# Four layers on one core: the order ahead of the attention steps, with the first values ahead of the ninth weight piece and the eleventh gather behind the first normalising

## Chip, cores and metric

One core of one Trainium2 chip. The metric is the device time of one execution in microseconds; the time of a kernel is the median of its runs.

## What is computed

x is 8 batches of 128 tokens with 512 features, float32. Four layers each add their output to it:

```python
x = x + L0(x)   # x W0^T + 2 * low-rank experts, the two best of 8 per token, softmax weights
x = x + L1(x)   # x W1^T + 0.5 * (x A[labeler]) B^T
x = x + L2(x)   # attention: 32 query heads, 8 key heads of 128, RMS norm and rotation of q and k,
                # 512 cached keys in pages (masked by length) and 128 new ones, softmax, Wo
x = x + L3(x)   # x W3^T + b + 2 * (x A[adapter]) B[adapter]
```

## The kernel before

Every engine has its own program, written out by hand; semaphores join them. Every float32 product is three matmuls (`matmul3`) of a rounded high part, copied by ACT, and a low part, subtracted by DVE or POOL.

**The slots.** L0 and L1 run in eight slots, one for each batch, k = 0 to 7 (`slot` on ACT and PE, `slot_step` on DVE). In slot k PE routes and multiplies for L0 of the next batch and does L1 of the batch before; x of L1 is transposed on PE, split by ACT `high_x1` (L963) and DVE `low_x1` (L1332), and multiplied from there (L78 to L80, PP). `low_yT`/`high_yT` (L1345, L978) split the transposed result, which SP stores to `x_parts` (`store_x`).

**The steps.** L2 runs as 64 steps, one for each key head and batch. Step 0 is prepared inside slots 6 and 7 and in what follows them in `beginning` of each engine; steps 1 to 62 come from `over_steps`, the last in `ending`. For each step, one step ahead: PE projects q and k, v (`q_project`, `kv_project`); DVE multiplies by the rotation tables (`q_rope_mults`, `k_rope_mults`, L1069), which POOL makes in `make_tables` (L703); POOL adds them (`k_rope_sums`, `q_rope_sums`, L578 and L579) and finds the norms (`norms`, L595 and L598); DVE normalises the new K (`k_norm`, L1090), PE transposes it (`kn_transpose`, L1478) and Q (`q_transpose`, L1470); ACT and DVE split both (`qT`, `knT`) and the cached K (`kT`, L807 and L1095). ACT's `kv` (L797, L798) copies the new V and sums squares of K, `q_squares` (L789) those of Q. In the step: PE scores each of four heads (`score`), DVE masks and finds the maximum (`mask_max`, L1114), ACT takes exp (L831), DVE the inverse sum, POOL scales (`normalise`, L603). One step later PE transposes the probabilities (L1508) and multiplies by V, two steps later it projects (`o_project`).

**Pages.** Cached K and V of one key head are fetched in eight chunks of all pages, one chunk a step, ten steps ahead (LEAD = 10): POOL issues an indirect DMA into a buffer (`gather_chunk`, L570), SP stores the buffer to `kT_pages` and `v_pages` (`store_chunk`, L386), and each step loads its batch's part from there (`load_kT` L400, `load_v` L409). The first eight gathers take turns in two buffers (`chunk` and KR); from the ninth on (index 8) there is only `chunk`, so each gather waits until the one before is stored:

```python
if not j.fixed:
    wait_apart(pool, chunk_stored[at], 32 * (count - 1), passed)
else:
    ge(pool, chunk_stored[at], 32 * (count - 1))
```

**Weights.** A head group's weights come in eight pieces of 128 x 640 (`load_piece`, L364), all through one buffer, Wraw; ACT makes the high part (`w_high_part`, L826), POOL the low part (`split_piece`, L162), and the buffer is free. The first group's pieces are loaded apart (`load_first_piece`), the last two through Wraw too. The ninth piece, index NPIECE = 8, is the first of the second group, AHEAD = 9 the index of the tenth.

**What sets the order.** Each engine does its instructions in the order written, and a wait holds all behind it. The same holds for the DMAs of SP's queue: a load whose semaphore isn't there holds every later load and store. In POOL's `step` the gather of ten steps ahead comes first, then the split of a piece, K and Q sums, norms, and the four scalings.

Of the kernel before, what the change touches and what calls it, by code (L numbers as in the profile page):

```python
# [36 lines left out]
NPIECE = 8  # L37
# [15 lines left out]
ON_DVE = 3  # L53
# [3 lines left out]
LEAD = 10  # L57
# [148 lines left out]
def program(nc, sem, v):  # L206
# [51 lines left out]
    AHEAD = NPIECE + 1  # L258
# [100 lines left out]
    with nc.Block() as block:  # L359
        @block.sync  # L360
        def _(sp):
# [94 lines left out]
            def beginning():  # L456
# [34 lines left out]
                for k in range(B - 2):  # L491
                    if k == 4:
                        sp.wait_ge(mask_made, 1)
                        sp.dma_start(mask_rows, mask[0:B, 0, 0:L]).then_inc(mask_stored, 16)
                    if k == 5:
                        sp.wait_ge(first_split, NPIECE - ON_DVE)
                        load_piece(NPIECE)
                    for s in range(2 * k - 2, 2 * k):
                        if 0 < k < 5:
                            store_chunk(Step(0, s))  # L500
                    store_x(k)
                    if k == 0:
                        load_rows(4)
                    if k == 1:
                        load_xT(7)
                    if k == 3:
                        load_first_piece(7)
                    if k in (3, 4):
                        load_x(Step(0, k - 3))
                    if k == 4:  # L510
                        load_kT(Step(0, 0))
                        load_kT(Step(0, 1))
                        load_v(Step(0, 0))
                        sp.wait_ge(mask_stored, 16)
                        load_mask(Step(0, 0))
                        load_mask(Step(0, 1))
                        store_chunk(Step(0, NCH))
                load_x(Step(0, 2))
                store_chunk(Step(0, NCH + 1))
                sp.wait_ge(w_split, 1)  # L520
                load_piece(AHEAD)
                store_chunk(Step(0, LEAD))
                store_x(B - 2)
                load_v(Step(0, 1))
                load_kT(Step(0, 2))
# [1 line left out]
                load_piece(AHEAD + 1)  # L527
                load_x(Step(0, 3))
                store_x(B - 1)
                load_mask(Step(0, 2))  # L530

            beginning()
# [19 lines left out]
        def _(pool):  # L552
# [167 lines left out]
            def beginning():  # L720
                iota(tokno[:, 0:1], [[0, 1]], 1)
                iota(enum, [[0, B], [1, E]], 0)
                iota(batch_no, [[1, B]], 0)
                iota(batch_in_side, [[0, B * R1 // P], [1, P // R1]], 0)
                iota(keyno, [[1, L]], 0)
                pool.memset(ident[:, :], 0.0).then_inc(zeros, 1)
                pool.wait_ge(zeros, 1)
                pool.affine_select(out=ident[:, :], in_=ident[:, :], compare_op=ALU.not_equal, fill=1.0, base=0,
                                   pattern=[[-1, P]], channel_multiplier=1).then_inc(zeros, 1)
                find_selections()  # L730
                pool.wait_ge(gated, 2)
                split_adapters(0)
                for i in range(KC + 1, 2 * KC + 1):
                    low_part_of(i)
                split_b1()
                pool.memset(neg_half[:, :], -0.5)
                pool.memset(mask[:, :, L:NK], 0.0)
                list_rows()
                find_angles()
                for i in range(6):  # L740
                    if i % 3 == 0:
                        gather_chunk(Step(0, i // 3 * 2))
                        gather_chunk(Step(0, i // 3 * 2 + 1))
                    if i >= ON_DVE:
                        split_first_piece(i)
                split_adapters(1)
                make_masks()
                gather_chunk(Step(0, 4))
                gather_chunk(Step(0, 5))
                split_first_piece(6)  # L750
                make_tables()
                gather_chunk(Step(0, 8))
                split_first_piece(7)
                k_rope_sums(Step(0, 0))
                q_rope_sums(Step(0, 0))
                norms(Step(0, 0))
                gather_chunk(Step(0, NCH + 1))
                split_piece(NPIECE, 1)
                gather_chunk(Step(0, LEAD))
                split_piece(AHEAD, 2)  # L760
                k_rope_sums(Step(0, 1))
                q_rope_sums(Step(0, 1))
                norms(Step(0, 1))
                for h in range(REP):
                    normalise(Step(0, 0), h)

            beginning()
            over_steps(pool, step)
# [16 lines left out]
        def _(act):  # L785
# [199 lines left out]
            def slot(k):  # L985
# [5 lines left out]
                if k + 2 < B:  # L991
                    high_x(k + 2)
                if k == 7:
                    q_squares(Step(0, 0))
                if k + 1 < B:
                    second_weight(k + 1)
# [8 lines left out]
                if k == 0:  # L1005
                    for i in range(KC + 1, 2 * KC + 1):
                        high_part(i)
                elif k == 7:
                    kT(Step(0, 0))
                elif k in (2, 3):  # L1010
                    for i in range(3):
                        high_first_piece(3 * k - 6 + i)
                elif k in (4, 6):
                    high_first_piece(6 if k == 4 else 7)
                if k == 6:
                    kv(Step(0, 0))
                if k == 7:
                    qT(Step(0, 0))
                    knT(Step(0, 0))
                    act.wait_ge(base_done, B)  # L1020
                    w_high_part(NPIECE, 1)

            def beginning():
                act.dma_start(x_raw[0], v["xT"][:, 0, :, :].rearrange("p c t -> p (c t)")).then_inc(xT_in[0], 16)
# [15 lines left out]
                high_x1(B - 1)  # L1040
                exp(first, 0)
                high_low(B - 1)
                exp(first, 1)
                act.wait_ge(x_stored, 32 * (B - 2))
                kT(second)
                high_yT(B - 2)
                w_high_part(AHEAD, 2)
                kv(second)
                exp(first, 2)
                q_squares(second)  # L1050
# [12 lines left out]
        def _(dve):  # L1063
# [288 lines left out]
            def slot_step(k):  # L1352
# [5 lines left out]
                if k + 2 < B:  # L1358
                    low_x(k + 2)
                if k == 7:  # L1360
                    q_rope_mults(Step(0, 0))
                if k + 1 < B:
                    gate(k + 1)
# [1 line left out]
                    low_low(k - 1)  # L1365
                if k > 1:
                    low_yT(k - 2)
                if k == 7:
                    kT(Step(0, 0))
                add(k)  # L1370
                if k > 0:
                    add1(k - 1)
                if 3 <= k < 3 + ON_DVE:
                    low_first_piece(k - 3)
                if k == 6:
                    dve.wait_ge(tabs_done, 8)
                    k_rope_mults(Step(0, 0))
                if k == 7:
                    qT(Step(0, 0))
                    k_norm(Step(0, 0))  # L1380
                    knT(Step(0, 0))

            def beginning():
# [19 lines left out]
                mask_max(first, 1)  # L1403
                negative_max(first, 1)
                low_low(B - 1)
                kT(second)
                low_yT(B - 2)
                k_rope_mults(second)
                mask_max(first, 2)
# [3 lines left out]
                mask_max(first, 3)  # L1413
                negative_max(first, 3)
                inverse(first, 1)
                inverse(first, 2)
                k_norm(second)
                add1(B - 1)
# [453 lines left out]
```

## Time and profile before

| | us |
|---|---|
| median of 3 runs | 1226.5 |
| lowest, highest | 1225.52, 1227.15 |
| the profiled execution's own time | 1227.87 |
| its span | 1226.2 |
| PE busy | 1206.2 (98%) |
| DVE busy | 892.2 (73%) |
| ACT busy | 749.4 (61%) |
| POOL busy | 730.1 (60%) |
| granted TensorE clock, mean | 0.998 |

The span is the profiled window of the core; the time of that execution lies 1.7 us above it. The three runs span 1.6 us. Lines in the profile (L1332) are those of the kernel before; where an operation is recorded by a helper (`matmul3`), all share its lines, L78 to L80, and the written tile tells them apart.

### The profile page before, as it was taken

The numbers are of one execution on the slowest core, as the hardware profiler recorded it, in microseconds if no ns is written. First come the engines' busy times: TensorE is split into PE (matmuls) and PEld (weight loads), VectorE is DVE, ScalarE is ACT, GpSimd is POOL, SyncE is SP. The second block draws the span as 40 slices with busy tenths as digits, with TensorE's granted clock in tenths as the row PEclk, the third lists the DMA queues.
The fourth block names the chain that finished last, engine by engine and source line by source line (L and its number), as shares of the span: only waits on it lengthen the run. The fifth ranks groups of instructions, "written<-read, shape, count | busy, mean of one in ns | idle before, by whom it ended". The sixth has DMA issues, their size and how long they took to land.

```text
span 1226.2 us, 28250 instructions
## 1 busy us (share of the span) xinstructions
PE 1206.2 (98%) x7132; PEld 1053.3 (86%) x7132; DVE 892.2 (73%) x2228; ACT 749.4 (61%) x2012; POOL 730.1 (60%) x901
## 2 busy tenths in 40 slices
PE   8997999999999999999999999999999999999998
PEld 6876888888888888888888888888888888888887
DVE  5654877777777777777777777777777777777753
ACT  3524666666676666676666676666676666676631
POOL 4784656656666656666666666666666666663521
PEclk9999999999999999999999999999999999999999
DMA  6677755445554445554455454445555555553101
GB/s 209 227 283 237 212 166 144 139 150 167 153 165 140 143 149 167 152 167 137 143 153 167 152 163 139 146 152 166 153 157 143 142 156 162 157 154 74 40 17 52
DMA packets 235709, 186.77 MB, mean 152 GB/s; under 512 B 142362, under 2 KB 185122, under 8 KB 235682
## 3 DMA queue, kind: packets, MB, share of 16 engines
q1 hardware_dynamic: 225026, 148.68, 42.3%
q0 software_dynamic: 10080, 36.70, 8.7%
q10 hardware_dynamic: 576, 1.05, 0.2%
q8 instruction: 14, 0.23, 0.1%
q14 instruction: 13, 0.11, 0.0%
HBM read 143.39 MB, written 43.00 MB: 152 GB/s over the span
## 4 chain that ended last, share of the span: by engine, by line
PE 89%; POOL 3%; DMA 2%; SPq 2%; DVE 1%; issue 1%; ACT 0%; ACTq 0%; POOLq 0%; DVEq 0%
PE SP L78 12%; PE SP L79 12%; PE SP L80 12%; PE PP L1508 11%; PE MB L78 7%; PE MB L80 7%; PE MB L79 7%; PE MA L78 6%; PE MA L80 6%; PE MA L79 6%; PE SP L1470 2%; DMA chunk<-in_kv_chunks,chunk_rows 1%; POOL WL L162 1%; PE MB L1478 1%; DMA Wraw<-in_W 0%
## 5 line engine op out<-in xcount | busy, mean ns | idle before, releaser
L842 ACT ACTIVATE PH<-PP 128x512 fp32r<-128x512 f32 x320 | 190.3, 596 | 239.7 <-PE MA L80 173.8
L603 POOL TENSOR_SCALAR S<-S,rinv 128x640 f32<-128x640 f32 x256 | 204.5, 799 | 199.0 <-DVE rinv L1129 198.2
L1114 DVE CUSTOM_DVE_ANT_0 S<-SP,mask 128x640 f32<-128x640 f32 x256 | 209.7, 819 | 74.2 <-PE SP L80 66.4
L1133 DVE TENSOR_TENSOR PL<-PP,PH 128x512 fp32r<-128x512 f32 x320 | 218.8, 684 | 41.0 <-ACT PH L842 40.9
L831 ACT ACTIVATE S<-S,nbias,rstd 128x640 f32<-128x640 f32 x256 | 234.7, 917 | 9.5 <-DVE nbias L1123 9.4
L1508 PEld LDWEIGHTS PP<-ident,S 128*128 128x128 f32 x1280 | 155.7, 141 | 35.2 <-DVE PL L1133 0.8
L1508 PE MATMUL PP<-ident,S 128*128 128x128 f32 x1280 | 181.3, 272 | 0.6 <-DVE PL L1133 0.6
L78 PE MATMUL SP<-KTP,QTP 128*128 128x320 f32 x512 | 169.9, 332 | 1.0 <-DVE QTP L1100 0.6
L79 PE MATMUL SP<-KTP,QTP 128*128 128x320 f32 x512 | 158.4, 309 | 0.0
L80 PE MATMUL SP<-KTP,QTP 128*128 128x320 f32 x512 | 158.0, 309 | 0.0
L78 PE MATMUL MA<-PH,VH 128*128 128x512 f32 x320 | 141.7, 443 | 0.4 <-DVE PL L1133 0.3
L578 POOL TENSOR_TENSOR roped<-rt 128x64 f32<-128x64 f32 (+1 forms) x128 | 68.0, 531 | 121.9 <-DVE rt L1069 121.8
L80 PE MATMUL MA<-PH,VL 128*128 128x512 f32 x320 | 126.2, 394 | 0.0
L79 PE MATMUL MA<-PL,VH 128*128 128x512 f32 x320 | 126.0, 394 | 0.0
L570 POOL DMA_INDIRECT chunk<-in_kv_chunks,rows x56 | 84.1, 1503 | 56.0 <-POOL rows L564 56.0
L78 PE MATMUL SP<-WH,X 128*128 (+1 forms) x272 | 113.1, 416 | 0.0
L79 PE MATMUL SP<-WL,X 128*128 (+1 forms) x272 | 107.9, 397 | 0.0
L80 PE MATMUL SP<-WH,X 128*128 (+1 forms) x272 | 107.6, 396 | 0.0
L162 POOL TENSOR_TENSOR WL<-Wraw,WH 128x640 f32 (+1 forms) x63 | 99.0, 1571 | 14.4 <-ACT WH L826 7.8
L78 PEld LDWEIGHTS SP<-KTP,QTP 128*128 128x128 f32 x512 | 96.8, 189 | 8.9 <-DVE mx L1114 1.8
L79 PEld LDWEIGHTS SP<-KTP,QTP 128*128 128x128 f32 x512 | 97.0, 189 | 5.7
L80 PE MATMUL MB<-WH,OL 128*128 (+1 forms) x256 | 101.4, 396 | 0.0
(212 smaller groups left out, 2924.6 us busy)
## 6 DMA issues: line engine op xcount, KB each, us to landing
X<-x_parts SPq DMA_DIRECT2D x64, 512.0 KB, 4.2
Wraw<-in_W SPq DMA_DIRECT2D x63, 320.0 KB, 3.3
kT_pages<-chunk SPq DMA_DIRECT2D x66, 256.0 KB, 2.5
v_pages<-chunk SPq DMA_DIRECT2D x66, 256.0 KB, 2.8
KR<-kT_pages SPq DMA_DIRECT2D x64, 256.0 KB, 5.3
VR<-v_pages SPq DMA_DIRECT2D x64, 256.0 KB, 2.9
mask<-mask_rows SPq DMA_DIRECT2D x64, 128.0 KB, 3.2
x_parts<-KTP SPq DMA_DIRECT2D x12, 256.0 KB, 3.0
```

What stands on the lines that cost most here:

```text
L78: pe.matmul(out, lhs[0], rhs[0], start=start, stop=False)
L79: pe.matmul(out, lhs[0], rhs[1], start=False, stop=False)
L80: return pe.matmul(out, lhs[1], rhs[0], start=False, stop=stop)
L162: return nc.gpsimd.tensor_tensor(lo, src, f32(hi), ALU.subtract)
L570: pool.indirect_dma_start(bounce[at], None, v["kv_chunks"], bass.IndirectOffsetOnAxis(ap=column, axis=0))\
L578: pool.tensor_tensor(o[:, :, 0:H], a[:, :, 0:H], b[:, :, H:D], ALU.subtract)
L603: pool.tensor_scalar(S[:, j.half, h, :], S[:, j.half, h, :], rinv[:, j.half, h:h + 1], 1.0, ALU.mult, ALU.mult).then_inc(probs, 1)
L831: act.activation(s, s, ACT.Exp, bias=nbias[:, j.half, h:h + 1], scale=rstd[:, j.half, h:h + 1], accum_out=rsum[:, j.half, h:h + 1]).then_i ...
L842: act.activation(P_parts(t)[0], pT_banks[t % 2], ACT.Copy).then_inc(p_high, 1)
L1114: dve.tensor_tensor_reduce(out=halves(S[:, j.half, h, :]), in0=halves(score_bank)[:, :, 0:NK // 2], in1=halves(mask[:, j.half, :]), scale=1.0,
L1133: dve.tensor_tensor(P_parts(t)[1], pT_banks[t % 2], f32(P_parts(t)[0]), ALU.subtract).then_inc(p_split, 1)
L1508: last = pe.transpose(pT_banks[t % 2][:, h * T:(h + 1) * T], S[:, j.half, h, t * P:(t + 1) * P], ident[:, :])
```

## The change

Only the program ahead of `over_steps` changes, on SP, POOL, ACT and DVE; PE's stays. No operation is added or removed.

```diff
@@ SP, beginning @@
-                    if k == 5:
-                        sp.wait_ge(first_split, NPIECE - ON_DVE)
-                        load_piece(NPIECE)
...
                     if k == 4:
                         load_kT(Step(0, 0))
-                        load_kT(Step(0, 1))
                         load_v(Step(0, 0))
                         sp.wait_ge(mask_stored, 16)
                         load_mask(Step(0, 0))
+                        sp.wait_ge(first_split, NPIECE - ON_DVE)
+                        load_piece(NPIECE)
+                        load_kT(Step(0, 1))
                         load_mask(Step(0, 1))
                         store_chunk(Step(0, NCH))
+                sp.wait_ge(w_split, 1)
+                load_piece(AHEAD)
                 load_x(Step(0, 2))
                 store_chunk(Step(0, NCH + 1))
-                sp.wait_ge(w_split, 1)
-                load_piece(AHEAD)
-                store_chunk(Step(0, LEAD))
                 store_x(B - 2)
...
                 store_x(B - 1)
+                store_chunk(Step(0, LEAD))
                 load_mask(Step(0, 2))
@@ POOL, beginning @@
                 norms(Step(0, 0))
+                split_piece(NPIECE, 1)
                 gather_chunk(Step(0, NCH + 1))
-                split_piece(NPIECE, 1)
-                gather_chunk(Step(0, LEAD))
                 split_piece(AHEAD, 2)
...
                     normalise(Step(0, 0), h)
+                gather_chunk(Step(0, LEAD))
@@ ACT, slot and beginning @@
                 if k == 7:
+                    kv(Step(0, 0))
                     q_squares(Step(0, 0))
...
-                elif k == 7:
-                    kT(Step(0, 0))
...
-                if k == 6:
-                    kv(Step(0, 0))
                 if k == 7:
                     qT(Step(0, 0))
-                    knT(Step(0, 0))
+                    kT(Step(0, 0))
                     act.wait_ge(base_done, B)
                     w_high_part(NPIECE, 1)
+                    knT(Step(0, 0))
...
                 high_low(B - 1)
+                w_high_part(AHEAD, 2)
                 exp(first, 1)
...
                 high_yT(B - 2)
-                w_high_part(AHEAD, 2)
                 kv(second)
@@ DVE, slot_step and beginning @@
                 if k == 7:
+                    dve.wait_ge(tabs_done, 8)
+                    k_rope_mults(Step(0, 0))
                     q_rope_mults(Step(0, 0))
...
+                add(k)
                 if k == 7:
-                    kT(Step(0, 0))
-                add(k)
+                    k_norm(Step(0, 0))
...
-                if k == 6:
-                    dve.wait_ge(tabs_done, 8)
-                    k_rope_mults(Step(0, 0))
                 if k == 7:
                     qT(Step(0, 0))
-                    k_norm(Step(0, 0))
+                    kT(Step(0, 0))
                     knT(Step(0, 0))
...
                 low_low(B - 1)
-                kT(second)
                 low_yT(B - 2)
...
                 inverse(first, 1)
+                kT(second)
                 inverse(first, 2)
```

SP's queue around the ninth piece (`Wraw<-in_W`; KR, VR and mask are the loads of K, V and mask, `kT_pages` and `v_pages` the stores of a chunk). Before:

```order
L400 DMA KR<-kT_pages 128x16x32 x2
L409 DMA VR<-v_pages 128x4x128
L378 DMA mask<-mask_rows 128x512 x2
L386 DMA kT_pages<-chunk 128x512
L386 DMA v_pages<-chunk 128x512
L364 DMA Wraw<-in_W 128x640
L441 DMA x_parts<-KTP 128x512 x2
```

And with the change:

```order
L400 DMA KR<-kT_pages 128x16x32
L409 DMA VR<-v_pages 128x4x128
L378 DMA mask<-mask_rows 128x512
L364 DMA Wraw<-in_W 128x640
L400 DMA KR<-kT_pages 128x16x32
L378 DMA mask<-mask_rows 128x512
L386 DMA kT_pages<-chunk 128x512
L386 DMA v_pages<-chunk 128x512
L441 DMA x_parts<-KTP 128x512 x2
```

The piece now goes ahead of the second K load, the second mask and the stores of the ninth chunk.

ACT behind the last slots' work (`WH<-Wraw` are the ninth and tenth piece, `KTP<-KR` the cached K, `KTP<-MB` the new K, `QTP<-PP1` the last x of L1, S the exps, `VH<-PP1` the copy of y). Before:

```order
L807 ACTIVATE KTP<-KR 128x512
L811 ACTIVATE QTP<-SP1 128x512
L815 ACTIVATE KTP<-MB 128x128
L826 ACTIVATE WH<-Wraw 128x640
L963 ACTIVATE QTP<-PP1 128x512
L831 ACTIVATE S,rsum<-S,nbias,rstd 128x640
L970 ACTIVATE OH<-PP0,select 128x128
L831 ACTIVATE S,rsum<-S,nbias,rstd 128x640
L807 ACTIVATE KTP<-KR 128x512
L978 ACTIVATE VH<-PP1 128x512
L826 ACTIVATE WH<-Wraw 128x640
L797 ACTIVATE VR<-MB 128x128
```

And with the change:

```order
L810 ACTIVATE QTP<-SP1 128x512
L806 ACTIVATE KTP<-KR 128x512
L825 ACTIVATE WH<-Wraw 128x640
L814 ACTIVATE KTP<-MB 128x128
L962 ACTIVATE QTP<-PP1 128x512
L830 ACTIVATE S,rsum<-S,nbias,rstd 128x640
L969 ACTIVATE OH<-PP0,select 128x128
L825 ACTIVATE WH<-Wraw 128x640
L830 ACTIVATE S,rsum<-S,nbias,rstd 128x640
L806 ACTIVATE KTP<-KR 128x512
L977 ACTIVATE VH<-PP1 128x512
L796 ACTIVATE VR<-MB 128x128
```

The ninth piece stands ahead of the new K, the tenth ahead of the second exp. POOL from the norms of step 0 to step 1 (`chunk<-in_kv_chunks` is a gather, WL a piece's low part, `S<-S,rinv` the scalings). Before:

```order
L598 TENSOR_TENSOR rstd<-var,neg_half 128x5
L570 DMA chunk<-in_kv_chunks,chunk_rows 128x1024
L162 TENSOR_TENSOR WL<-Wraw,WH 128x640
L570 DMA chunk<-in_kv_chunks,chunk_rows 128x1024
L162 TENSOR_TENSOR WL<-Wraw,WH 128x640
...
L603 TENSOR_SCALAR S<-S,rinv 128x640 x4
L570 DMA chunk<-in_kv_chunks,chunk_rows 128x1024
L162 TENSOR_TENSOR WL<-Wraw,WH 128x640
```

And with the change:

```order
L597 TENSOR_TENSOR rstd<-var,neg_half 128x5
L162 TENSOR_TENSOR WL<-Wraw,WH 128x640
L569 DMA chunk<-in_kv_chunks,chunk_rows 128x1024
L162 TENSOR_TENSOR WL<-Wraw,WH 128x640
...
L602 TENSOR_SCALAR S<-S,rinv 128x640 x4
L569 DMA chunk<-in_kv_chunks,chunk_rows 128x1024 x2
L162 TENSOR_TENSOR WL<-Wraw,WH 128x640
```

The eleventh gather now stands directly ahead of the twelfth, which is the first of step 1.

## Rows read from the trace of the kernel before

**Rows 1.** Waits of PE, 85 to 140 us: us in total, times, longest.

```profile
PE PP L78 <- DVE QTP L1332: 5.2, 2, 3.1
PE MB L1478 <- DVE knew L1090: 2.3, 2, 1.9
```

**Rows 2.** Two stretches: us, busy per engine, granted clock, DMA share, GB/s.

```profile
108.00:113.00 5.00, 5.00 (x29) 4.96 (x30) 1.87 (x7) 1.48 (x4) 0.26 (x1) 0.66 0.55 186
140.00:1190.00 1050.00, 1048.30 (x6256) 920.76 (x6255) 800.30 (x1991) 683.97 (x1855) 638.99 (x795) 1.00 0.49 144
```

**Rows 3.** SP's DMA issues, 40 to 142 us: start, us held, DMA, count.

```profile
91.03 4.30 SPq L400 DMA_DIRECT2D KR<-kT_pages  x2
95.44 2.80 SPq L409 DMA_DIRECT2D VR<-v_pages  x1
...
100.25 0.47 SPq L364 DMA_DIRECT2D Wraw<-in_W  x1
...
110.25 0.33 SPq L386 DMA_DIRECT2D kT_pages<-chunk  x1
110.62 0.43 SPq L386 DMA_DIRECT2D v_pages<-chunk  x1
111.10 0.46 SPq L364 DMA_DIRECT2D Wraw<-in_W  x1
117.55 0.33 SPq L386 DMA_DIRECT2D kT_pages<-chunk  x1
```

**Rows 4.** DMA issues of 88.8 to 103 us: count, KB, us to landing.

```profile
KR<-kT_pages SPq DMA_DIRECT2D x2, 256.0 KB, 8.1
Wraw<-in_W SPq DMA_DIRECT2D x1, 320.0 KB, 5.6
...
VR<-v_pages SPq DMA_DIRECT2D x1, 256.0 KB, 5.2
...
v_pages<-chunk SPq DMA_DIRECT2D x1, 256.0 KB, 5.3
chunk<-in_kv_chunks,chunk_rows POOLq DMA_INDIRECT x1, 8.1
```

**Rows 5.** Timeline of ACT: start, us, line, operation, count [idle before, releaser].

```profile
112.90 0.92 ACT L831 ACTIVATE S<-S,nbias,rstd 128x640 f32<-128x640 f32 x1 [2.40 <-DVE nbias L1123]
...
114.34 0.58 ACT L978 ACTIVATE VH<-PP 128x512 fp32r<-128x512 f32 x1
115.81 0.74 ACT L826 ACTIVATE WH<-Wraw 128x640 fp32r<-128x640 f32 x1 [0.89 <-DMA Wraw<-in_W]
```

**Rows 6.** Timeline of DVE, 115 to 120 us.

```profile
115.08 0.68 DVE L1345 TENSOR_TENSOR VL<-PP,VH 128x512 fp32r<-128x512 f32 x1
...
116.08 0.82 DVE L1114 CUSTOM_DVE_ANT_0 S<-SP,mask 128x640 f32<-128x640 f32 x1
...
118.13 1.27 DVE L1069 TENSOR_TENSOR rt<-SP,tabs 128x512 f32<-128x512 f32 x2
```

**Rows 7.** Timeline of POOL, 91 to 127 us.

```profile
91.48 1.55 POOL L162 TENSOR_TENSOR WL<-Wraw,WH 128x640 fp32r<-128x640 f32 x1
...
95.46 1.21 POOL L598 TENSOR_TENSOR rstd<-var,neg_half 128x5 f32<-128x5 f32 x1
105.33 1.06 POOL L570 DMA_INDIRECT chunk<-in_kv_chunks,chunk_rows  x1 [8.66 <-DMA v_pages<-chunk]
...
113.58 0.96 POOL L570 DMA_INDIRECT chunk<-in_kv_chunks,chunk_rows  x1 [5.32 <-DMA v_pages<-chunk]
116.63 1.56 POOL L162 TENSOR_TENSOR WL<-Wraw,WH 128x640 fp32r<-128x640 f32 x1 [2.10 <-ACT WH L826]
...
122.58 3.12 POOL L603 TENSOR_SCALAR S<-S,rinv 128x640 f32<-128x640 f32 x4
125.87 1.10 POOL L570 DMA_INDIRECT chunk<-in_kv_chunks,chunk_rows  x1 [0.17 <-issue]
```

**Rows 8.** Timeline of PE: the transpose of the third new K.

```profile
137.36 0.27 PE L1478 MATMUL MB<-ident,knew 128*128 128x128 f32 x1
```

## The prediction

> **What bounds the kernel now.** I read first who waited for whom on PE, then PE's busy time and clock by stretch, then the timelines of SP, ACT, DVE and POOL between 90 and 137 us. From 140 to 1190 us PE is busy for 1048.30 of 1050.00 us at full clock [rows 2]: once the sequence of 64 steps runs, the time is PE's own work, and a delay or a gain ahead of it is carried to the end unchanged. What the change can touch is PE's idle time ahead of the steps. Between 85 and 140 us these are two waits for the low part of a transposed x, 5.2 us together, the longest 3.1, and two for the new K rows, 2.3 [rows 1]; the rest is small. On top of that the granted clock averaged 0.66 from 108 to 113 us, with PE busy all the time [rows 2], which is some 3.4 us at half (1.2 of 2.4 GHz): 5.0 x 0.34 = 1.7 us lost. So some 9 or 10 us is all there is, and only what comes through to the first steps counts.
>
> The longest wait is the ninth piece of weights (index 8). SP issues it only at 100.25, behind both K loads, the values, two masks and a chunk's stores [rows 3]; it takes 5.6 us to land [rows 4], and ACT's copy of it stands in front of the x that PE wants.
>
> **The change, part by part.** No engine gets more or less work; PE's order is untouched. I work along one chain, on the profiled execution's clock.
>
> 1. *Tables.* K's rope products on DVE and the ACT reader of K and V move from the end of the seventh slot into the eighth, behind the transposed x. They waited for POOL's tables, and with them the x; the first of the two x waits, 5.2 - 3.1 = 2.1 us [rows 1], goes. The norms on POOL keep their place behind the eighth piece's low part and end at 96.7 (95.46 + 1.21 [rows 7]); PE reaches the first K transpose about then or a microsecond later, and the K row, now made ahead of DVE's other work, is ready. So 2.1 of x and 1.9 of K row go here, but not at the end, since what follows is late for another reason.
>
> 2. *Ninth piece.* It is issued behind one K load, the values and one mask, and not before the eighth piece's low part is made (91.48 + 1.55 = 93.0 [rows 7]). SP was held for 3.8 us at the second K load (4.30 for both, 0.39 of it the first) and for 2.80 at the values [rows 3]. With the second K load behind, I take the values as held for the same 2.8 from 91.5, the mask 0.5, so issue by 95.2; 5.0 to land, between 4.7 (next piece, step 3) and 5.6 [rows 4], gives 100.2. Ends: issue at 93.0, the K load not in the way, a mask and 4.7: 98.3. Everything in front as slow as before (values landed at 95.44 + 5.2 = 100.6 [rows 3, 4], then a mask and the piece): 102.5. The taken value lies between, and its neighbour row is the piece itself. ACT now does this piece ahead of the new K's copy, so the first score's second half starts at about 101.5, against 103.4 before; PE waits there 2 to 3 us.
>
> The rows show the K loads landing 8.1 us after issue at the median, the first thus at about 99, and the ninth gather, issued at the same time, after 8.1 too [rows 3, 4]. The Trainium skill ("DMA: Bandwidth & Descriptors", queues, rings and completion order) says that descriptors start in ring order and that the semaphore write lands only after every earlier write of that DMA engine. By that rule the piece can't signal before those two, which speaks against the early end: it would land at 99 at best, and the gain at that end would be 0.7 us less. The trace agrees so far as the two K loads, issued in that order, landed in it.
>
> 3. *Tenth piece* (index 9). It no longer waits on SP for the tenth gather's chunk, only for POOL's low part of the ninth: 0.65 for ACT's copy (0.74 in its row, the next one starts 0.1 before its end), 0.1, 1.55 for the low part [rows 5, 7], 0.1 on SP, then 4.7 to land (111.10 to 115.81 [rows 3, 5]; 5.6 at worst). 100.2 + 7.1 = 107.3, against 115.8. But ACT now takes it ahead of the second exp. What hangs behind: 0.65 for the piece, 2.0 from that exp's start to the end of the copy of y (112.90 to 114.92 [rows 5]), 0.1, then on DVE 1.85 to the third maximum's end (115.08 to 116.93 [rows 6]; the second K low part, moved away, stood ahead of it), 0.1, 1.25 for the second head group's rope products. Together 6.0: these end at 113.3, against 119.4 (118.13 + 1.27) before. PE waits about 2 us for the third maximum ahead of the last score, again for the late piece.
>
> The moved K low part (0.7 us on DVE) now fills a wait for POOL's norms and costs nothing; its reader is a microsecond later still.
>
> 4. *Normalising.* From the end of the rope products to the end of the fourth normalising took 125.70 - 119.40 = 6.3 us [rows 6, 7] (sums, norms, four scalings without a gap). It now ends at 119.6, 6.1 us earlier. Were this all, the kernel would gain 6 us.
>
> 5. *Eleventh gather* (index 10). It stood ahead of the tenth piece's split and was issued at 113.58; now it goes behind the fourth normalising, at 119.8. The twelfth (index 11) is the first thing POOL does in the first step, and it must wait until the eleventh chunk is stored, since both use one buffer. Before, that store was issued at 117.55 and long done, so the twelfth went at 125.87 with only the usual 0.17 ahead [rows 3, 7]. Now: 4.5 to land (between 113.58 to 117.55 and 105.33 to 110.25 [rows 3, 7]), 0.4 for the first of two stores, 3.0 from the second's issue to the next gather (110.62 to 113.58): the twelfth starts at 127.6. Queued behind it on POOL are its own 1.1, the low part 1.55, K sums 0.6, and what took 122.58 - 119.40 = 3.2 before [rows 6, 7], Q sums and norms, the norms being 1.6 of it (1.21 and the small one ahead); then 0.3 for the K row. Q is rotated at 132.4 and PE can transpose the third K at 134.15. PE did that at 137.36 [rows 8]. Without that wait of POOL, PE would be there 6.1 us early, at 131.3; so it stands 2.8 us, most of it ahead of the rotated Q.
>
> 6. *SP's order.* The x of batch 6, the second values and third K load are no longer behind the eleventh chunk; they are wanted in the first step and later, and go out earlier than before. The third mask now follows the eleventh chunk's stores, at about 125, and is wanted in the second step. Nothing.
>
> Sum: 137.36 - 134.15 = 3.2 us earlier, and PE-bound from there. Clock: the slow stretch lies inside what the chain replaces, so its 1.7 us are not counted again. The profiled execution took 1227.87 us (span 1226.2), 1.4 above the median of 1226.5; the same 3.2 off the median gives **1223.3**.
>
> Between ends: the ninth piece 1.9 early or 2.3 late, the tenth 0.9 late, the gather loop 0.5 early, or 6.2 late if gather and store land as they did around 95 us (8.1 and 5.3 [rows 4] instead of 4.5 and some 2.7). I take little of that last end, since SP stands at that very store then and issues nothing else. A measurement can tell about 0.2% from no change, 2.5 us.
>
> **Rivals.**
>
> *A, the pieces come early.* With only one K load in front and the DMA queues emptier from 100 us on, the ninth piece lands at 98.3 and the tenth takes 3.5 instead of 4.7, which no row here shows. Then the chain is 1.9 + 1.2 = 3.1 shorter: 6.3 us faster, 1220.2. For it: SP's queue carries a K load less ahead of the piece. Against: the landings of 8.1 [rows 4]. Chance 0.15.
>
> *B, the clock falls again.* It averaged 0.66 right behind PE's waits of 1.9 and 3.1 [rows 1, 2]. The change leaves PE waits of 2 to 3 us at 99, 2 at 110 and 2.8 in all at 130 to 134. At the first two a slower PE is hidden in the chain above; at the last it is not and costs the same 1.7 us: 1.5 us faster, 1225.0. The Trainium skill ("TensorE: Matmul & The Clock Gate", Part 1) says that throttled is the default state and activity releases it, which is for B; against it, the x wait of 2.1 us was followed by no slow stretch: the trace agrees with the page for the two waits close together and not for this one. Chance 0.15.
>
> *C, slower: the ninth piece is late after all.* It now stands in front of the new K's copy, and the tenth in front of the second exp. If the ninth lands as late as before, 105.8, because the first K load, the values and the gather take the queues anyway, all from step 2 on moves by 5.6, and a tenth piece that takes the 5.6 us of such a queue adds 0.9: 6.5 - 3.2 = 3.3 us slower, 1229.8. It decides at 100.2 + 3.2 = 103.4: a ninth piece that lands later is a loss. This is also the case in which the change doesn't do what it says, as the piece would be issued earlier and land no sooner. For it: landing times of 8.1 in that stretch [rows 4]. Against: 256 KB of K, a mask and two stores of a chunk are no longer ahead of it. Chance 0.10.
>
> **How the numbers follow.** Forecast 0.60, A 0.15, B 0.15, C 0.10. The forecast's own gain, 1.0 to 5.0 us over most of its ends, is over 2.5 us in 0.43, less in 0.15, and in 0.02 (every landing crowded) a loss. Faster: 0.43 + A 0.15 = 0.58. No difference: 0.15 + B 0.15 + 0.02 of C = 0.32. Slower: 0.02 + 0.08 of C = 0.10. The range takes in A's nearer half, from 1220.5, and goes up to 1227.0, half a microsecond past no change; C and the crowded end lie outside.
>
> **What would show it.** The piece's DMA issue at about 95 and ACT's copy of it at about 100; no x wait at 92; the waits of PE for the third maximum at 110 to 112; POOL's twelfth gather with an idle of 7 to 8 us in front of it that a store of the chunk ends; PE waiting some 2 us for the rotated Q at 130. Wrong if: POOL has no such idle (then the gain is 6), the ninth piece lands after 103.4, or PE's clock is low beyond 130 us.

## The result, and the profile after

| | before | after |
|---|---|---|
| median, us | 1226.66 | 1229.22 |
| lowest to highest of 12 runs | 1224.45 to 1229.05 | 1226.15 to 1231.47 |
| profiled execution | 1227.87 | 1228.88 |
| its span | 1226.2 | 1227.3 |
| PE busy in it | 1206.2 | 1209.5 |
| granted clock, mean | 0.998 | 0.996 |

Ratio 1.0019, 95% interval 1.0011 to 1.0026: the change costs 0.19%, some 2.5 us. It was forecast to gain 3.2. That is just inside the 0.2% taken as no change, but on the other side of it, and 2.2 us above the range. (Medians of before differ by up to 0.6 us between the sets of runs below; each experiment's ratio is against the runs of before taken beside it.)

The waits of PE from 85 to 140 us, after:

```profile
PE SP L1466 <- POOL roped L578: 2.6, 1, 2.6
PE MB L1474 <- DVE knew L1087: 1.8, 2, 1.1
PE SP L78 <- DVE KTP L1102: 1.4, 1, 1.4
PE SP L78 <- issue: 0.7, 1, 0.7
```

Both x waits of [rows 1] are gone, and so is 0.5 us of the waits for the new K row. In their place stand 1.4 for the new K's low part (behind the ninth piece), 0.7 just ahead of it, and 2.6 for the rotated Q. With the small ones the waits fell from 8.9 to 7.0 us, yet PE's busy time rose by 3.3 us, although PE does the same work. The windows of PE say why (length, busy of PE, PEld, DVE, ACT, POOL, granted clock, DMA share, GB/s):

```profile
103.00:109.00 6.00, 6.00 (x28) 5.89 (x27) 1.92 (x6) 2.12 (x4) 2.48 (x2) 0.50 0.92 336
136.00:137.00 1.00, 0.15 (x1) 0.15 (x1) 1.00 (x2) 0.00 (x0) 1.00 (x2) 0.81 0.51 209
137.00:140.00 3.00, 3.00 (x8) 2.42 (x9) 1.41 (x5) 0.28 (x1) 2.15 (x4) 0.50 0.70 196
140.00:1190.00 1050.00, 1048.30 (x6256) 921.14 (x6256) 799.79 (x1990) 684.59 (x1855) 637.00 (x794) 1.00 0.50 144
```

The clock is at its lower level (1.2 GHz) for 6 us from 103, as PE gets to work behind the waits of 0.7 and 1.4 us, and again for 3 us from 137, behind those of 2.6 and 1.1. Before there was one such stretch [rows 2]. From 140 us on nothing differs: 1048.30 busy at full clock in both.

The chain, row by row. SP's issues (start, us held, DMA):

```profile
91.71 3.42 SPq L409 DMA_DIRECT2D VR<-v_pages  x1
...
96.04 0.42 SPq L364 DMA_DIRECT2D Wraw<-in_W  x1
...
102.68 0.34 SPq L364 DMA_DIRECT2D Wraw<-in_W  x1
...
126.52 0.44 SPq L386 DMA_DIRECT2D v_pages<-chunk  x1
```

ACT:

```profile
100.27 0.74 ACT L825 ACTIVATE WH<-Wraw 128x640 fp32r<-128x640 f32 x1 [1.66 <-DMA Wraw<-in_W]
...
106.76 0.74 ACT L825 ACTIVATE WH<-Wraw 128x640 fp32r<-128x640 f32 x1 [0.64 <-DMA Wraw<-in_W]
109.19 0.92 ACT L830 ACTIVATE S<-S,nbias,rstd 128x640 f32<-128x640 f32 x1 [1.69 <-DVE nbias L1120]
```

DVE:

```profile
107.47 0.82 DVE L1111 CUSTOM_DVE_ANT_0 S<-SP,mask 128x640 f32<-128x640 f32 x1 [3.93 <-PE SP L80]
...
108.33 0.82 DVE L1120 SCALAR_TENSOR_TENSOR nbias<-mx,rstd 128x1 f32<-128x1 f32 x1
...
113.17 1.29 DVE L1066 TENSOR_TENSOR rt<-SP,tabs 128x512 f32<-128x512 f32 x2
...
135.94 0.85 DVE L1087 TENSOR_SCALAR knew<-roped,rstd 128x128 f32<-128x128 f32 x1 [2.81 <-POOL rstd L597]
```

POOL:

```profile
107.59 1.54 POOL L162 TENSOR_TENSOR WL<-Wraw,WH 128x640 fp32r<-128x640 f32 x1 [1.79 <-ACT WH L825]
...
117.98 3.12 POOL L602 TENSOR_SCALAR S<-S,rinv 128x640 f32<-128x640 f32 x4
121.28 1.10 POOL L569 DMA_INDIRECT chunk<-in_kv_chunks,chunk_rows  x1 [0.18 <-issue]
129.88 0.94 POOL L569 DMA_INDIRECT chunk<-in_kv_chunks,chunk_rows  x1 [7.51 <-DMA v_pages<-chunk]
...
135.92 2.43 POOL L602 TENSOR_SCALAR S<-S,rinv 128x640 f32<-128x640 f32 x3
```

PE:

```profile
134.39 0.66 PE L1466 MATMUL SP<-ident,roped 128*128 128x128 f32 x4 [2.59 <-POOL roped L578]
...
136.85 0.48 PE L1474 MATMUL MB<-ident,knew 128*128 128x128 f32 x1 [1.11 <-DVE knew L1087]
```

Every station of the forecast is there, in its order: the pieces early, the fourth normalising done 4.6 us earlier than before (121.10 against 125.70), and then POOL's 7.51 us in front of the twelfth gather, ended by the store of the chunk. The third K transpose stands at 136.85, still 0.5 us ahead of [rows 8] and 2.7 behind the forecast. The 3 us at half clock behind it turn that into a loss: 0.5 - 1.5 = 1.0 slower, where the spans differ by 1.1 (from this transpose to the end it is 1090.45 us, before 1088.84). A low clock beyond 130 us is one of the signs that the prediction named for being wrong.

### The profile page after: what moved, and what is told of

It is laid out like the page before. It is cut to its first block, busy times and chain, and to the rows that moved or that the text cites. A ratio compares the mean times of both kernels' runs of the same rounds, so it can differ in the third digit from the quotient of the medians.

```text
span 1227.3 us, 28250 instructions
## 1 busy us (share of the span) xinstructions
PE 1209.5 (99%) x7132; PEld 1056.8 (86%) x7132; DVE 894.4 (73%) x2228; ACT 750.0 (61%) x2012; POOL 729.5 (59%) x901
## 4 chain that ended last, share of the span: by engine, by line
PE 89%; POOL 4%; DMA 2%; issue 2%; SPq 1%; DVE 1%; ACT 0%; ACTq 0%; POOLq 0%; DVEq 0%
PE SP L78 12%; PE SP L79 12%; PE SP L80 12%; PE PP L1504 11%; PE MB L80 7%; PE MB L78 7%; PE MB L79 7%; PE MA L78 6%; PE MA L80 6%; PE MA L79 6%; PE SP L1466 2%; POOL WL L162 1%; PE MB L1474 1%; DMA KR<-in_kv_chunks,chunk_rows 0%; DMA tabs<-in_W 0%
## 5 line engine op out<-in xcount | busy, mean ns | idle before, releaser
L78 PE MATMUL MB<-WH,OH 128*128 (+1 forms) x256 | 101.4, 396 | 0.0
```

The costliest lines, as they stand in the source:

```text
L78: pe.matmul(out, lhs[0], rhs[0], start=start, stop=False)
```

## The experiments

The line numbers of variants shift by one or more; the operations tell the rows apart.

### The eleventh gather: undone, and alone

e1 is the kernel after with the gather ahead of K's sums instead of behind the fourth normalising, and its stores one place earlier in SP's queue:

```diff
@@ POOL, beginning @@
                 split_piece(AHEAD, 2)
+                gather_chunk(Step(0, LEAD))
                 k_rope_sums(Step(0, 1))
...
                     normalise(Step(0, 0), h)
-                gather_chunk(Step(0, LEAD))
@@ SP, beginning @@
+                store_chunk(Step(0, LEAD))
                 store_x(B - 1)
-                store_chunk(Step(0, LEAD))
```

> The changed kernel with one thing different: the eleventh gather is issued behind the tenth piece's low part and ahead of the K sums of step 1 (its chunk is stored ahead of the last x), instead of behind the fourth normalising. Theory (the twelfth gather's wait for that store holds POOL for 7.5 us, PE then waits 2.6 us for the rotated Q and 1.1 for the K row, and the clock falls to half behind these waits, 1.7 us): all 5.4 us come back against the changed kernel, so about 1223.8, some 2.5 to 3 us faster than before; POOL has no idle over 1 us ahead of the twelfth gather and the clock from 130 to 145 us is 1.00. Rival (the slow stretch from 103 to 109 us is what costs, and the gather's wait is covered): within 1 us of the changed kernel.

Measured: 1224.32, ratio 0.998 (0.9971 to 0.9989). POOL's eleventh and twelfth gather, then two windows of PE:

```profile
113.52 0.95 POOL L569 DMA_INDIRECT chunk<-in_kv_chunks,chunk_rows  x1 [3.83 <-DMA v_pages<-chunk]
...
124.62 1.10 POOL L569 DMA_INDIRECT chunk<-in_kv_chunks,chunk_rows  x1 [2.97 <-DMA v_pages<-chunk]
```

```profile
103.00:108.00 5.00, 5.00 (x22) 4.76 (x21) 0.86 (x3) 2.06 (x4) 1.16 (x2) 0.50 1.03 366
...
133.00:138.00 5.00, 5.00 (x28) 4.21 (x27) 3.56 (x10) 3.61 (x8) 3.65 (x5) 1.00 0.45 142
```

One moved gather makes the loss a gain: 4.9 us between the medians. The twelfth gather goes 5.3 us earlier, PE has no wait for Q, and with the wait the second slow stretch has gone. The first is untouched. One part was not as expected: the twelfth gather was to wait for under 1 us and still waits 2.97 for the store.

e2 puts gather and store at their exact places of before, ahead of the tenth piece's low part:

```diff
@@ POOL, beginning @@
                 gather_chunk(Step(0, NCH + 1))
+                gather_chunk(Step(0, LEAD))
                 split_piece(AHEAD, 2)
...
                     normalise(Step(0, 0), h)
-                gather_chunk(Step(0, LEAD))
@@ SP, beginning @@
+                store_chunk(Step(0, LEAD))
                 store_x(B - 2)
...
                 store_x(B - 1)
-                store_chunk(Step(0, LEAD))
```

> The changed kernel with the eleventh gather and its store put back to their exact places of before: ahead of the tenth piece's low part on POOL, ahead of the seventh x on SP. Theory: the wait in step 1 goes (3.7 us of PE waits and 1.7 of clock), but POOL's low part of the tenth piece now stands behind a gather that waits for the tenth chunk's store until about 112.7, so K and Q sums end 1.3 us later, and SP holds the third K load until about 117.5, which may cost ACT up to 1.5 us: 2.6 to 4.1 us faster than the changed kernel, 1225 to 1226.6. Rival (that the place is free either way): the same time as the changed kernel, 1229.

Measured: 1226.5, ratio 1.0 (0.9991 to 1.0009). POOL:

```profile
113.98 0.93 POOL L569 DMA_INDIRECT chunk<-in_kv_chunks,chunk_rows  x1 [8.96 <-DMA v_pages<-chunk]
```

The gather waits 8.96 us for the tenth chunk's store, and holds the low part of the tenth piece and all sums behind it: the early pieces bring nothing. So the gather did have to leave this place; it was moved too far.

e3 is the kernel before with the gather and its store late and nothing else changed:

```diff
@@ kernel before, POOL and SP, beginning @@
                 split_piece(NPIECE, 1)
-                gather_chunk(Step(0, LEAD))
...
                     normalise(Step(0, 0), h)
+                gather_chunk(Step(0, LEAD))
...
                 load_piece(AHEAD)
-                store_chunk(Step(0, LEAD))
...
                 store_x(B - 1)
+                store_chunk(Step(0, LEAD))
```

> The kernel before with only the eleventh gather moved behind the fourth normalising and its store moved to the place of the change. Theory: the fourth normalising ends at 125.7, the twelfth gather can start only 8.6 us later, PE transposes the third K 15.8 us after the normalising instead of 11.7: 4.1 us slower, and 1.7 more if the clock falls again behind PE's waits: 1230.7 to 1232.5. Rival (the gather is covered by other work): 1226.7.

Measured: 1231.67, ratio 1.0042 (1.0029 to 1.0056). POOL and PE:

```profile
133.88 0.95 POOL L570 DMA_INDIRECT chunk<-in_kv_chunks,chunk_rows  x1 [7.37 <-DMA v_pages<-chunk]
```

```profile
138.39 0.90 PE L1470 MATMUL SP<-ident,roped 128*128 128x128 f32 x3 [2.46 <-POOL roped L579]
```

The loop's idle (7.37) and PE's wait (2.46) are those of the kernel after, and the clock behind it averages 0.66 from 138 to 143 us. The late gather costs some 5 us on either kernel (5.3 between the medians here, 4.9 in e1). Not all of the 5.3 need be the gather's: in this profile the clock is also low from 94 to 98 us, ahead of anything that was moved (the rows stand further down).

### The ninth piece: undone

```diff
@@ kernel after, SP, beginning, k == 4 @@
-                        sp.wait_ge(first_split, NPIECE - ON_DVE)
-                        load_piece(NPIECE)
...
+                    if k == 5:
+                        sp.wait_ge(first_split, NPIECE - ON_DVE)
+                        load_piece(NPIECE)
```

> The kernel after with one part undone: SP loads the ninth piece behind the second K load, the second mask and the stores of the ninth chunk, as before. All else stays, the late eleventh gather too. Theory (the delay runs through the chain piece, new K, second score, probabilities, normalising, late gather, its store, twelfth gather): the piece lands at about 106 (5.5 later than the 100.3 of the kernel after), the fourth normalising ends at 125 or later, the twelfth gather goes at 134 to 136, and the time is 4 to 6 us above the kernel after, 1233 to 1235 (ratio 1.005 to 1.007). Rival (the early piece is worth little, since other loads in the queue land at the same time or the clock takes it back): within 2 us of the kernel after, 1229 to 1231.

Measured: 1233.16, ratio 1.0064 (1.005 to 1.0077); the medians stand 3.9 us above the kernel after, the ratios 0.45% (5.5 us). ACT and PE:

```profile
104.46 0.74 ACT L826 ACTIVATE WH<-Wraw 128x640 fp32r<-128x640 f32 x1 [6.57 <-DMA Wraw<-in_W]
```

```profile
105.74 0.64 PE L78 MATMUL SP<-KTP,QTP 128*128 128x320 f32 x1 [6.35 <-DVE KTP L1103]
```

The piece lands 4.2 us later, not 5.5, and PE stands for 6.35 us at the new K, since ACT's order puts the piece ahead of it. The fourth normalising ends at 126.4 (123.28 + 3.12), the twelfth gather goes at 135.23. The delay runs through the chain to the end: with ACT's order as it is, the early piece is worth 4 to 5.5 us in the kernel after.

### The clock

Extra transposes into a bank that is free then, whose result nobody reads, keep PE busy in its waits (work added, none left out). e5 fills the wait for Q, e6 also the one for the new K:

```diff
@@ PE, q_transpose, e5 and e6 @@
+                if j.fixed and j.n == 2:
+                    pe.wait_ge(qT_split, j.n)
+                    for i in range(22):
+                        pe.transpose(turn_bank[:, 0:T], ident[:, :], ident[:, :])
                 pe.wait_ge(q_roped, j.n + 1)
@@ PE, score, e6 @@
                     if h == 0 and a == 1:
+                        if j.fixed and j.n == 0:
+                            for i in range(12):
+                                pe.transpose(h_bank, ident[:, :], ident[:, :])
                         pe.wait_ge(knT_split, j.n + 1)
```

> The changed kernel with 22 extra transposes of the identity (0.11 us apart, 2.4 us) put into PE's wait of 2.6 us for the third rotated Q; nothing else moves. Theory (the clock falls because PE stands still there): the wait itself stays, since POOL sets it, but the clock from 136 to 140 us is 1.00, and about 1.7 us come back: 1227.5. Rival (the clock falls on its own schedule and not for this wait): half clock in the same place, 1229. Rival (work is late and not the clock): 22 more transposes cost time.

Measured: 1228.9, ratio 1.0016 (1.0007 to 1.0025). The clock is at 1.00 from 133 us on, and yet the time is that of the kernel after: not what was expected. In the profiled execution ACT copied the ninth piece 1.1 us later than in that of the kernel after and the tenth 3.0 us later (109.80), so this pair of traces shows no more than that the stretch went; where the gain went e6 shows.

> As the one before, and 12 extra transposes ahead of the second half of the first score, in PE's wait of 1.4 us for the new K. Theory: the slow stretch from 103 to 109 goes too. There the second maximum was read at 107.5 from a score made at half clock, and the second exp starts at 109.2 only behind it, although the tenth piece was copied by 107.5: at full clock this chain is 1.5 to 2 us shorter, so 1225.5 to 1226. Rival (only the second stretch reaches the end): as the one before, 1227.5.

Measured: 1227.6, ratio 1.0007 (0.9998 to 1.0016), 1.6 us under the kernel after, though the two intervals overlap; mean clock 1.000 in the profiled execution. Not the 1225.5 to 1226 expected. The number is that of the rival, but not for its reason: the trace shows the first stretch reaching the end and the second not. PE's two rows, ACT's twelfth piece and POOL's thirteenth gather:

```profile
135.22 0.33 PE L1478 MATMUL MB<-ident,knew 128*128 128x128 f32 x1 [1.11 <-DVE knew L1087]
...
145.63 0.47 PE L78 MATMUL MB<-WH,OH 128*128 128x512 f32 x1 [1.12 <-ACT squares L797]
```

```profile
142.94 0.74 ACT L825 ACTIVATE WH<-Wraw 128x640 fp32r<-128x640 f32 x1 [2.54 <-DMA Wraw<-in_W]
```

```profile
139.60 1.60 POOL L569 DMA_INDIRECT chunk<-in_kv_chunks,chunk_rows  x1 [1.86 <-DMA v_pages<-chunk]
```

The first fill brings the K transpose forward by 1.63 us (136.85 to 135.22): that is what the first slow stretch cost the chain, through the second maximum. Of it, 0.66 is the small operation behind that maximum, 0.16 here and 0.82 in the kernel after, where it ran beside POOL's low part. The second should bring the 1.5 to 1.7 of the second stretch on top. But the spans differ by 1.7 (1225.6 against 1227.3), not 3.2, and from the K transpose to the end it is 1090.38, as long as in the kernel after: PE now runs into a wait of 1.12 at 145.63 that the kernel after does not have. In front of it ACT stood 2.54 us for the next weight piece, which SP had issued behind the twelfth chunk's stores. A faster PE meets the late DMAs of the gather loop; as I read it, what the second stretch costs is not to be had while the gather is late. That fits e5's missing gain as well, whose profile has the same wait with 0.7.

### Better orders

e4 is e1 with ACT's copy of the new K and the last x of L1 ahead of the ninth piece; e7 moves e4's gather behind the norms, ahead of the scalings; e8 is e7 with the tenth piece back behind the copy of y; e9 is e8 with the gather at e4's place.

```diff
@@ e4, ACT @@
                     kT(Step(0, 0))
-                    act.wait_ge(base_done, B)
-                    w_high_part(NPIECE, 1)
                     knT(Step(0, 0))
...
                 high_x1(B - 1)
+                act.wait_ge(base_done, B)
+                w_high_part(NPIECE, 1)
                 exp(first, 0)
@@ e7 to e4, POOL @@
-                gather_chunk(Step(0, LEAD))
                 k_rope_sums(Step(0, 1))
                 q_rope_sums(Step(0, 1))
                 norms(Step(0, 1))
+                gather_chunk(Step(0, LEAD))
@@ e8 to e7, and e9 to e4, ACT @@
                 high_low(B - 1)
-                w_high_part(AHEAD, 2)
                 exp(first, 1)
...
                 high_yT(B - 2)
+                w_high_part(AHEAD, 2)
```

> As the first of these, and ACT copies the new K and the last transposed x ahead of the ninth piece instead of behind it. Theory: PE's wait of 1.4 us for the new K's low part at 101.5 goes and most of the 0.7 ahead of it stays, so the clock stays at full from 102 to 109 us (3.4 us there); since the chain behind goes through the tenth piece (landing at 106.7) and not through PE, only 1 to 2 us of this reach the end: 1222 to 1223. Rival (the slow stretch costs all of its 3.4 us): 1220.4. Rival (piece first was right, as the chain through the tenth piece is later by its delay): no faster than the first of these or slower.

Measured: 1223.42, ratio 0.9976 (0.9966 to 0.9986). The slow stretch at 103 us is gone (clock 1.00), but a wait of 2.4 for the third maximum takes its place at 110.81 (the tenth piece's copy stands ahead of the second exp), with a mean clock of 0.79 behind it from 113 to 118. 0.9 us under e1, whose interval overlaps: the gain is not separated from none, and the time lies just above the 1222 to 1223 expected.

> The kernel with the new K ahead of the ninth piece, and the eleventh gather moved once more, from ahead of the K sums of step 1 to behind its norms and ahead of the four scalings. Theory: POOL stood 2.0 us longer than DVE's K products needed because that gather waited for the tenth chunk's store until 113.1; behind the norms (115.2) it waits for nothing and costs its own 1.0. The third K's transpose was PE's and not POOL's by then (waits of 0.5 and 0.4), so 0.9 to 1.5 us faster than the kernel with the gather ahead of the sums, 1222 to 1222.5. Rival (later by its own 1 us, as all four scalings move): 1223.5 or more.

Measured: 1224.5, ratio 0.998 (0.9971 to 0.9989): the rival's, no gain over e4. PE waits 3.6 us for maxima and 1.2 for a scaling.

> As the one before, and ACT copies the tenth piece behind the copy of y, where the kernel before has it, instead of ahead of the second exp. Theory: PE's wait of 2.4 us for the third maximum at 108.4 goes, and the half clock behind it (2.0 us); the rope products end at 110 instead of 112; what then sets the scalings is the gather's wait for the store at 113.1. 2.5 to 3.5 us faster than the one before: 1219 to 1220. Rival (the tenth piece's split and the next load become the bound, as Wraw is free 1 us later): no gain over the one before.

Measured: 1222.61, ratio 0.9963 (0.9951 to 0.9976), the lowest median found, 4 us under the kernel before and 6.6 under the kernel after. The 1219 to 1220 expected it is not: 1.9 us under e7 instead of 2.5 to 3.5, and its interval overlaps those of e7 and e4. POOL's eleventh, twelfth and thirteenth gather:

```profile
114.64 1.06 POOL L569 DMA_INDIRECT chunk<-in_kv_chunks,chunk_rows  x1 [0.19 <-issue]
...
123.22 1.02 POOL L569 DMA_INDIRECT chunk<-in_kv_chunks,chunk_rows  x1 [3.72 <-DMA v_pages<-chunk]
...
135.67 1.10 POOL L569 DMA_INDIRECT chunk<-in_kv_chunks,chunk_rows  x1 [2.83 <-DMA v_pages<-chunk]
```

The eleventh gather finds the tenth chunk already stored and holds nothing; the twelfth goes at 123.22, 6.7 us earlier than in the kernel after, though it and the thirteenth still wait 3.72 and 2.83 for a store; the windows show a clock of 1.00 from 103 to 143 us.

> The new K ahead of the ninth piece, the tenth piece behind the copy of y, and the eleventh gather ahead of the second K sums (where e4 had it), with its stores ahead of x of batch 7. Theory: what counted in e8 is that the tenth piece no longer stands ahead of the second exp; the place of the gather adds or takes little, as long as it goes out some 7 us or more ahead of the twelfth. Then about 1222.5, as e8 (ratio 0.9965 to the kernel before), twelfth gather with an idle of 0 to 2 us. Rival (the gather ahead of the sums holds the sums and so Q and the third K transpose): over 1224.

Measured: 1223.7, ratio 0.9984 (0.9975 to 0.9993). The theory fell: not 1222.5, and no better than e4; it lies just under the rival's 1224, whose reason the rows show. POOL and PE's wait:

```profile
114.28 0.95 POOL L569 DMA_INDIRECT chunk<-in_kv_chunks,chunk_rows  x1 [4.51 <-DMA v_pages<-chunk]
```

```profile
PE SP L1466 <- POOL roped L578: 4.6, 1, 4.6
```

Here the gather waits 4.51 us for the tenth chunk's store with the sums behind it, and PE waits 4.6 for Q, again with a slow stretch behind (0.72 from 118 to 123). With the tenth piece behind y, what the sums need is ready early, and then the gather's place decides. Each of e8's two edits alone (e7, e9) is no faster than e4. Whether the two together gain on e4 is not shown: e8's median is 0.8 us lower, but the intervals overlap.

## Why the prediction was wrong

Against its steps, times of the profiled execution:

1. *Tables.* Right: no x wait; the K row at 96.94.
2. *Ninth piece.* Right to 0.1: copied at 100.27, forecast 100.2, and by luck: issued at 96.04, not 95.2 (the values held SP 3.42, not 2.8), it landed in 4.2 us, not 5.0, and the two misses cancel. That PE waits 2 to 3 us here was 2.2 (0.74 and 1.43).
3. *Tenth piece.* Copied at 106.76, forecast 107.3. But the rope products end at 114.46, not 113.3. What was late was not the piece: the second maximum started at 107.47, behind a score at half clock, and the small operation behind it took 0.82 instead of 0.16. The expected 2 us of wait for the third maximum turned into slow matmuls.
4. *Normalising.* 121.10, forecast 119.6; 1.2 of it from step 3, 0.3 in its own length (6.64 for 6.3).
5. *The gather loop.* Right in kind, idle and releaser as named (7.51, a store). Gather to gather took 8.60, forecast 7.8. From there to the K transpose took 6.97, forecast 6.55; the parts named there (1.1, 1.55, 0.6, 3.2, 0.3) add up to 6.75, so 0.2 is a slip in the sum, and the K row took 0.85 for 0.3 (below).
6. *SP's order.* The third mask went out at 127.0 for 125, at no cost in PE's waits. But the stores of the late chunks also stand ahead of a weight piece on that queue; e6 shows it as the next wait once PE is faster. The step held this to be nothing, and so it is at the half clock only. With it falls "and PE-bound from there" in the sum.

The K transpose was 2.7 late by 1.2 + 0.3 + 0.8 + 0.4. That alone would have left 0.5 us of gain: no change.

**The step that failed** is the sentence on the clock under the sum: "the slow stretch lies inside what the chain replaces, so its 1.7 us are not counted again." It treats the old stretch as removed and gives the new waits none. The trace has two: one at 103 that delays the chain by 1.6 (e6), and one at 137 behind the whole of the chain. Rival B had the second, with its cause and price (1.7 by that text; 1.6 here, 1090.45 against 1088.84 from the K transpose to the end), at a chance of 0.15. It held the first to be "hidden in the chain above", and it was the chain: the second maximum hangs on a score. In B the chance was held down by one wait, 2.1 us alone, that had been followed by full clock. That was one execution. e3 is the same program up to there and has the same wait (2.13 us, ending at 92.80; before 2.14, at 92.42), and yet their windows differ in the clock, first before, then e3:

```profile
93.00:98.00 5.00, 5.00 (x30) 4.28 (x30) 1.60 (x3) 1.89 (x10) 3.42 (x7) 1.00 1.07 244
```

```profile
93.00:98.00 5.00, 5.00 (x24) 4.43 (x24) 1.98 (x4) 2.00 (x10) 3.64 (x7) 0.66 1.12 257
```

Nor does it take two waits close together: the slow stretches of e4 at 111 and of e9 at 117 follow one of 2.41 and one of 4.60. So the wait of 2.6 for Q should have carried the price in the forecast. The Trainium skill ("TensorE: Matmul & The Clock Gate", Part 1) has throttled as the default that activity releases; the slow stretches behind the waits in the trace after agree with it.

The clock is not all of it. In e6, with neither slow stretch, the K transpose is at 135.22, still 1.1 later than forecast, and behind it other waits take what the clock had taken; the kernel is no faster than before (1.0007). And the kernel after took 1226.15 in its two runs with a mean clock of 0.999, where 11 runs of the kernel before at 0.999 took 1223.86 to 1226.47, on average 1225.8. At full clock, too, the gain of 3.2 would not have been there: the sum also fails by the 0.8 of the gather loop and by taking PE as bound by nothing else from the K transpose on.

The measured 1229.2 is close to rival C's 1229.8, but C's cause is absent: it needed a ninth piece later than 103.4, and this one was copied at 100.27.

With the loop's and the norms' rows as measured and B as the forecast, the sum is -3.2 + 2.7 + 1.7 = 1.2 slower; the profiled pair differs by 1.0, its spans by 1.1. The medians differ by 2.5. What the remaining 1.3 is, no run settles: the profiled execution of before (1227.87) lies 1.2 above its median, that of after (1228.88) within 0.4 of its own, so it may be no more than which execution was profiled.

## What to carry to other kernels

A single buffer that a gather fills and a store empties is a loop with a period: from issue to issue 8.2 to 8.9 us in seven of the orders here, and 9.7 to 11.1 in e1, e4 and e9. Place each gather by that period on both sides: far enough behind the last store that it waits for nothing and holds nothing, and a full period ahead of the next. No order here has both. The places of the change and of e8 (also e7's) have the first, and of the two e8's costs less, as the twelfth gather waits 3.72 instead of 7.51. e2's has the second and holds POOL for 8.96; e1's, e4's and e9's hold POOL for 3.8 to 4.5 and still leave the twelfth a wait of 2.1 to 3.0.

When a sum ends in "PE gets there earlier", price the waits that are left by the clock they bring, and if a score at half clock feeds the chain, put it into the chain.

Undoing one edit of several says what it costs with the others there (e1: 4.9 us), not what it is worth alone; here e3 had to show that (5.3 us).

## What the runs showed of the hardware

*Small operations of DVE beside POOL.* The K row (128x128) takes 0.29 us at 96.94, when POOL is idle, and 0.85 at 135.94, where POOL starts its first scaling at 135.92; it ends with that scaling. In e3 and e6, in the same place, 0.85 again. The negative maximum (128x1) takes 0.16, but 0.82 at 108.33, beside POOL's low part that ends at 109.13, where DVE ends at 109.15. That they wait for something POOL holds is my reading of the coinciding ends; no run was made for it.

*Time follows the clock.* The 12 runs of the kernel after, with the mean clock of each: 1226.15 at 0.999 (two runs), 1227.3 to 1228.7 at 0.997, 1228.9 to 1230.4 at 0.996, 1230.2 and 1231.5 at 0.994. The same program differs by 5.3 us between executions, with 0.001 of mean clock standing for about 1 us (5.3 us over 0.005): how long the slow stretches last is not fixed by the order alone.

*Landing times.* The ninth piece's copy started at 100.27 in the kernel after and at 101.33 in e5, where nothing ahead of it was changed: SP issued it at 96.04 and at 96.90, and it landed 4.2 and 4.4 us later.
